# Attention's rows added to X, centred and squared tile by tile in the attention loop, with the first body's normalisation, exp and tables moved into a written-out last pair

## Chip, cores and metric

One core of a Trainium2 (trn2) chip runs the kernel. The metric is the device time of one execution in microseconds (us), as the median of several runs; the profile is of one further execution.

## What is computed

A four-layer graph network over 6250 nodes of 96 features and 100000 edges. Each layer normalises X per node, applies relu, runs its graph operation and adds the result to X. Only the seam between the first two layers matters here:

```
h = relu(layernorm(x))
x = x + h + attention(h, src, dst)     # per edge: clip(q.k), exp, weighted sum of v, divided by the sum
h = relu(layernorm(x))
x = x + softmax_conv(h, src, dst)      # needs exp(h) and h*exp(h) for every node
```

The normalisation takes a row's mean away, divides by sqrt(variance + 1e-5) and needs all 96 features of a node.

## The kernel before, in words

The 6250 nodes are 49 tiles of 128 rows (one node per partition). X, H (normalised rows) and T are [128, 49, 96] float32 in SBUF. Seven tiles make a *body*; there are seven bodies.

**Attention loop.** `attention_and_adjacency` (L1124) takes the edges of a tile in 25 groups, five groups a *step* (`CHUNK` = 5, called e or c in the code), so five steps a tile and ten a *pair* of tiles. `paired` (L1456) writes, for each engine apart, a loop over the 24 full pairs, and the last single tile (tile 48) after it. Every engine works its own instructions off in the order of the code and waits on semaphores:

- VectorE (DVE), `vector_step` (L1280), in step c: `score` (L1213, q times k, L1219) and `score_sum` (L1222, L1226) of the edges of step c - 2; then the one-hot matrices of step c, `turn_source` (L1237), `turn_destination` (L1242, two instructions, which release TensorE); in a tile's first step `factors` (L1250 to L1261); then `one_hots` (L1269, L1273); and, in a tile's last step, `invert` (L1278), the reciprocal of the softmax denominators of the tile before.
- TensorE (PE), `tensor_step` (L1389), in step c: gathers of the edges of c - 1 (`take`, L1350, `query`, L1362), `build` (L1386), then `total` (L1373), which sums the weighted values of the edges of c - 3.
- GpSimd (POOL), `gpsimd_step` (L1326), in step c: `weigh` (L1303) of the edges of c - 3, which first waits for VectorE's one-hots of c - 1; `clip` (L1298) of those of c - 2, which waits for VectorE's score sum; and right behind `invert`, once a tile, `normalize` (L1316: L1319, then L1322), which writes the tile's attention rows into `k.R` (T).
- ScalarE (ACT), `scalar_step` (L1441): copies out of PSUM (`copy_kv` L1432, `evacuate` L1405, `widen` L1422, `copy_sums` L1439) and `exponent` (L1412).

`invert` of a tile is VectorE's last instruction in the tile's border step; the next VectorE instruction is `score` of the following step. `normalize` follows `invert` on GpSimd at once, and `weigh` of the following step follows `normalize`.

**The seam.** After the loop VectorE runs `first_norm` (L1483): `add_rows` of body 0 (L1511, seven tiles in one instruction) and `Norm.center` (L308 to L312), then `variance` (L322, L324); ScalarE squares (L317), GpSimd takes the power -1/2 (L336), VectorE shrinks (L342), ScalarE takes exp (L1497). In `softmax_dense` (L1686) the other bodies follow one by one: `center` (L1770), `square`, `variance`, `power`, `shrink`, exp (L1791), `product` (L1776) and the splitting of exp(h) and h*exp(h) into two float16 parts each, in the table U: ScalarE L1793, L1795, L1797, L1799, VectorE L1782, L1784. TensorE's next phase (L1629) runs over the bodies r of U: it waits for `lo2`, the last part of body r, and for ring slot r, a DMA that SyncE issues; slot 0 is loaded before the end of the loop, the others after the last tile's `normalize`.

Of the kernel before, what the change touches and what calls it, by code (L numbers as in the profile page):

```python
# [11 lines left out]
P = 128  # L12
# [9 lines left out]
RUN = 34  # L22
# [63 lines left out]
class Beat(Sig):  # L86
# [1019 lines left out]
def attention_signals(k):  # L1106
# [11 lines left out]
    k.added = k.sig("added")  # L1118
# [5 lines left out]
def attention_and_adjacency(k, ctx):  # L1124
# [30 lines left out]
    LAG, SENT, SP_LAG = 5, 7, 9  # L1155
# [124 lines left out]
    def vector_step(X, c, first=False, chunks=CP):  # L1280
        for x, e in lagged(X, c, 2, first, chunks):
            score(x, e)
            score_sum(x, e)
        for x, e in lagged(X, c, 0, first, chunks):
            turn_source(x, e)
            turn_destination(x, e)
            if e % CHUNKS == 0:
                factors(x, e)
            one_hots(x, e)
        for x, e in lagged(X, c, LAG, first, chunks):  # L1290
            if e % CHUNKS == CHUNKS - 1:
                invert(x, e // CHUNKS)
# [148 lines left out]
    def scalar_step(X, c, first=False, chunks=CP):  # L1441
        for x, e in lagged(X, c, 4, first, chunks):
# [13 lines left out]
    def paired(eng, step, lag=LAG, meanwhile=None, until=None):  # L1456
# [3 lines left out]
        with eng.Fori(0, PAIRS - 1) as X:  # L1460
# [4 lines left out]
        for c in range(lag, until or last_chunks + lag + 1):  # L1465
            step(PAIRS - 1, c, chunks=last_chunks)
            if meanwhile and c == last_chunks:
                meanwhile()

    def vector():  # L1470
# [28 lines left out]
    norm = Norm(k)  # L1499
    vector(), gpsimd(), paired(pe, tensor_step), scalar(), paired(sp, sync_step, SP_LAG)  # L1500
# [185 lines left out]
def softmax_dense(k, ps, bank, low, Y, Ua):  # L1686
# [5 lines left out]
    with ExitStack() as ctx:  # L1692
        cols = 4 * D + 1
        U = low[:, 0:2 * TILES * cols].bitcast(F16).rearrange("p (t c) -> p t c", c=cols)
        verdict = Verdict(k, bank)
# [12 lines left out]
        def vector():  # L1708
            v.memset(U[:, :, cols - 1:cols], 1.0).then_inc(k.u_set.sem, 1)
            product(0)  # L1710
            remainders(0)
            center(1)
            norm.variance(1)
            for b in range(1, BODIES):
                if b + 1 < BODIES:
                    center(b + 1)
                norm.shrink(b)
                if b + 1 < BODIES:
                    norm.variance(b + 1)
# [7 lines left out]
            k.ln_std.base -= BODIES  # L1727
# [58 lines left out]
        def scalar():  # L1786
            for b in range(BODIES):
                t = tiles_of(b)
                if b:
                    a.wait_ge(k.ln_h.sem, k.ln_h.at(b + 1))  # L1790
                    a.activation(k.T[:, t, :], k.H[:, t, :], ACT.Exp).then_inc(k.exps.sem, 1)  # L1791
# [683 lines left out]
def gnn(nc, x_in, edges, qw, kw, vw, w1, b1, w31, b31, w32, b32, out):  # L2475
    with ExitStack() as top:
# [14 lines left out]
        k.identb = k.buf(top, "identb", [P, P], BF16)  # L2491
# [3 lines left out]
        k.tri = k.buf(top, "tri", [P, P], BF16)  # L2495
# [15 lines left out]

        with ExitStack() as ctx:
            k.kv = k.buf(ctx, "kv", [P, BTILES, 2, 2 * D], F16)
            k.slots = k.buf(ctx, "slots", [P, 4, BTILES, GROUPS], U16)
            k.rows = k.buf(ctx, "rows", [P, HOMES, CHUNK, 2, P], F16)
            k.slot_rows = flat(k.R[:])[:, -11 * P:].bitcast(F16).rearrange("p (n e) -> p n e", e=P)
            k.score_unit = k.buf(ctx, "score_unit", [P, 1], F32)
            k.v_unit = k.buf(ctx, "v_unit", [P, 1], F32)
            k.bound = k.buf(ctx, "bound", [P, 2], F32)
            with ExitStack() as c2:  # L2520
                k.edges = k.buf(c2, "edges", [P, 2, GROUPS, RUN], I32)
                k.dall = k.buf(c2, "dall", [SCAN, COLS], I32)
                constants_and_loads(k, x_in, edges, (qw, kw, vw, w1, b1, w31, b31, w32, b32))
                bucket_edges(k, c2, edges, Projection(k, c2))
            attention_and_adjacency(k, ctx)
# [3 lines left out]
        fits = dense_layers(k, out)  # L2529
# [27 lines left out]
```

## Time and profile before

| what | value |
|---|---|
| median of 3 runs | 3923.91 us (3923.82 to 3924.47) |
| profiled execution, its own time | 3923.84 us |
| its span, first to last instruction | 3921.8 us |
| mean granted TensorE clock | 0.994 of full speed |
| attention loop | about 203 to 1062 us |
| sums of the second layer (L1629) begin | 1072.12 us |

The profile names engines PE, PEld (weight loads), DVE, ACT, POOL and SP. An instruction's row has its start, its duration, engine, line and operation, and in brackets the idle time of the engine before it with what ended that.

### The profile page before, as it was taken

The page shows a single profiled execution, that of the slowest core. Times are in us where ns is not written, and L with a number is a line of the kernel's source. Part 1 is how long each engine was busy: PE and PEld are TensorE (multiplying, and loading weights), DVE is VectorE, ACT ScalarE, POOL GpSimd, SP SyncE. Part 2 cuts the span into 40 slices and gives each one's busy share as a digit, 9 for nine tenths or more (in the row PEclk, how much of TensorE's full clock was granted, in tenths as well). Part 3 has the DMA queues.
Part 4 walks back from the last instruction along what each step waited for, and adds up shares of the span by engine and source line. Part 5 has one row for each costly group of instructions (what it writes and reads, how often), then busy time and mean ns, then how long its engine had stood idle before and what let it go on. Part 6 is the DMA issues. An engine that isn't in the chain of part 4 may idle for free.

```text
span 3921.8 us, 122765 instructions
## 1 busy us (share of the span) xinstructions
PE 3832.9 (98%) x45431; PEld 3646.3 (93%) x45431; DVE 1713.3 (44%) x4298; ACT 1387.4 (35%) x4250; POOL 603.1 (15%) x728
## 2 busy tenths in 40 slices
PE   5899999999999999999999999999999998999999
PEld 4799999999856669999999999999999998999999
DVE  9999999999953324222222222222222222331211
ACT  6878888888731102221222122212221221111110
POOL 1056666666600000000000000000000000000000
PEclk9999999999999999999999999999999999999999
DMA  3089999999943334555555555555555555666675
GB/s 66 21 200 233 233 238 231 234 233 233 244 140 113 111 102 177 201 205 205 201 201 203 205 201 202 204 205 201 202 203 205 201 202 175 204 220 212 208 216 159
DMA packets 440692, 749.99 MB, mean 191 GB/s; under 512 B 200491, under 2 KB 332203, under 8 KB 440536
## 3 DMA queue, kind: packets, MB, share of 16 engines
q1 hardware_dynamic: 437738, 744.57, 61.9%
q0 software_dynamic: 1360, 2.79, 0.4%
q8 instruction: 119, 1.95, 0.2%
q10 hardware_dynamic: 1438, 0.37, 0.0%
q14 instruction: 37, 0.30, 0.0%
HBM read 621.77 MB, written 83.32 MB: 180 GB/s over the span
## 4 chain that ended last, share of the span: by engine, by line
PE 93%; DVE 5%; issue 1%; ACT 1%; DMA 0%; POOL 0%; SPq 0%; DVEq 0%; ACTq 0%; POOLq 0%
PE sum L2015 50%; PE sum L1629 20%; PE pk L1350 10%; PE pr L1373 7%; PE pq L1362 3%; PE pc L1386 2%; DVE onerank L884 1%; PE l L526 1%; DVE prodb L874 1%; DVE bt L857 1%; DVE vals L867 0%; PE l L510 0%; PE sum L1840 0%; DVE far L862 0%; DVE H L220 0%
## 5 line engine op out<-in xcount | busy, mean ns | idle before, releaser
L2015 PE MATMUL sum<-u,ring 128*128 128x192 f16 x12005 | 993.8, 246 | 0.0
L2015 PEld LDWEIGHTS sum<-u,ring 128*128 128x128 fp8e4 x12005 | 992.7, 98 | 0.3
L2015 PE MATMUL sum<-y,ring 128*128 128x192 f16 x11662 | 962.9, 246 | 0.0
L2015 PEld LDWEIGHTS sum<-y,ring 128*128 128x128 fp8e4 x11662 | 962.2, 98 | 0.0
L1629 PE MATMUL sum<-u,ring 128*128 128x385 f16 (+1 forms) x4802 | 606.5, 287 | 7.0 <-issue 4.6
L1629 PEld LDWEIGHTS sum<-u,ring 128*128 128x128 fp8e4 x4802 | 434.8, 98 | 167.9 <-issue 7.1
L2024 DVE TENSOR_TENSOR z<-lo,sum 128x96 f32<-128x96 f32 x441 | 112.2, 254 | 985.5 <-ACT lo L2039 985.2
L1350 PE MATMUL pk<-kv,hT 128*128 128x192 f16 x4900 | 486.4, 247 | 1.8 <-DVE hT L1242 1.8
L1350 PEld LDWEIGHTS pk<-kv,hT 128*128 128x128 f16 x4900 | 410.5, 99 | 2.1 <-DVE hT L1242 1.9
L1432 ACT ACTIVATE kvs<-pk 128x384 f32<-128x384 f32 x735 | 303.4, 437 | 110.8 <-PE pk L1350 95.9
L2039 ACT ACTIVATE lo<-sum 128x96 f32<-128x96 f32 x441 | 110.6, 251 | 651.6 <-PE sum L2015 651.3
L1373 PE MATMUL pr<-wv,hs_wide 128*128 128x101 f32 x2450 | 322.0, 279 | 2.0 <-POOL wv L1303 2.0
L1298 POOL TENSOR_SCALAR sc<-sc,bound 128x20 f32<-128x20 f32 x245 | 278.9, 1138 | 235.8 <-DVE sc L1226 235.8
L1373 PEld LDWEIGHTS pr<-wv,hs_wide 128*128 128x128 f32 x2450 | 293.5, 192 | 2.3 <-POOL wv L1303 2.3
L1303 POOL TENSOR_TENSOR wv<-kvs,wv 128x480 f32<-128x480 f32 x245 | 246.8, 1007 | 204.5 <-DVE hd L1273 153.8
L1629 PE MATMUL sum<-y,ring 128*128 128x192 f16 x2401 | 202.2, 246 | 0.0
L1629 PEld LDWEIGHTS sum<-y,ring 128*128 128x128 fp8e4 x2401 | 199.0, 98 | 0.1
L1405 ACT ACTIVATE row<-pc 128x512 uint16<-128x512 f32 (+1 forms) x343 | 186.0, 546 | 1.1 <-PE pc L1386 0.2
L1422 ACT ACTIVATE hs_wide<-hs 128x640 f32<-128x640 bf16 x245 | 180.0, 735 | 0.0
L1219 DVE TENSOR_TENSOR qk<-pq,kvs 128x480 f32<-128x480 f32 x245 | 160.3, 654 | 42.6 <-ACT kvs L1432 42.6
L2027 DVE SCALAR_TENSOR_TENSOR uf<-z,col_g,H 128x96 f32<-128x96 f32 x441 | 140.6, 319 | 80.2 <-DVE z L2024 80.2
L1242 DVE TENSOR_SCALAR hT<-rows,dpid 128x640 f16<-128x640 f16 x490 | 165.8, 380 | 0.0
(269 smaller groups left out, 3084.0 us busy)
## 6 DMA issues: line engine op xcount, KB each, us to landing
ring<-adjacency_t SPq DMA_DIRECT2D x490, 800.0 KB, 4.3
ring<-adjacency SPq DMA_DIRECT2D x147, 896.0 KB, 4.9
rows<-slot_rows_d SPq DMA_DIRECT2D x249, 320.0 KB, 4.0
adjacency<-row SPq DMA_DIRECT2D x49, 800.0 KB, 4.6
adjacency_t<-col SPq DMA_DIRECT2D x49, 800.0 KB, 4.6
col<-row SPq DMA_TRANSPOSE x245, 4.2
X<-H POOLq DMA_DIRECT2D x7, 336.0 KB, 5.6
X<-in_x_dram SPq DMA_DIRECT2D x6, 336.0 KB, 5.3
```

The costliest lines, as they stand in the source:

```text
L1219: v.tensor_tensor(qk[i][:].rearrange("p (g d) -> p g d", d=D), pq[i][:, 0:CHUNK * D].rearrange("p (g d) -> p g d", d=D), kv[i][:, :, 0:D], ...
L1242: t = v.tensor_scalar(halves(hT[i][:, 1 + m, :, :]), halves(rows[h][:, :, 1, :]), k.dpid[:, m:m + 1], None, ALU.is_equal)
L1298: pool.tensor_scalar(sc[i][:], sc[i][:], k.bound[:, 0:1], k.bound[:, 1:2], ALU.min, ALU.max).then_inc(k.clipped.sem, 1)
L1303: pool.tensor_tensor(wv[i][:, :, 0:D].rearrange("p g (h d) -> p g h d", d=DH), kv[i][:, :, D:2 * D].rearrange("p g (h d) -> p g h d", d=DH ...
L1350: t = pe.matmul(pk[n][:, place:place + 2 * D], hT[i][:, 1 + m, g, :], k.kv[:, 2 * (g0 + g) + m, part, :], start=m == part == 0, stop=m == ...
L1373: t = pe.matmul(pr[:, 0:AV], hs_wide[e % HOMES][:, g, :], wv[i][:, g, :], start=g0 + g == 0, stop=g0 + g == GROUPS - 1)
L1405: a.activation(flat(row[b][:, g:g + count, :]), pc[u % 2][:, 0:count * P], ACT.Copy, accum_out=rowsum[:, bass.ds(X * (2 * UP) + u, 1)]).th ...
L1422: a.activation(flat(hs_wide[e % HOMES][:]), hs[e % 2][:].rearrange("p g a t -> p (g a t)"), ACT.Copy).then_inc(k.wide.sem, 1)
L1432: a.activation(flat(kv[i][:, 2 * n:2 * n + count, :]), pk[n][:, 0:count * 2 * D], ACT.Copy).then_inc(k.kv_out.sem, 1)
L1629: t = pe.matmul(self.ps[j][:, 0:self.cols], w[:, q, (j + odd) // 2, :, (j + odd) % 2], U[:, r * RING + q, 0:self.cols], start=r == q == 0, ...
L2015: m = pe.matmul(ps[r][:, 0:2 * D], w[:, t // 2, :, t % 2], n["this"][:, t, 0:2 * D], start=t == 0, stop=t == TILES - 1)
L2027: v.scalar_tensor_tensor(uf[j][:], z[:, j, :], k.g[:, tile], flat(k.H[:, tile, :]), ALU.mult, ALU.add).then_inc(k.uf.sem, 1)
```

## The change

The rows of each tile are added to X, summed, centred and squared inside the attention loop instead of per body after it. `centre_row` puts three VectorE instructions, each waiting for the one before, at the head of the steps that follow a tile's `normalize`; `square_row` puts one ScalarE instruction, with its accumulated sum, into the step after. They work on one tile, 128x96, and address it by the loop's register. The last full pair is written out behind the loop. During the last tile GpSimd takes body 0's power, VectorE shrinks it, ScalarE takes its exp, and its product and table parts are made around the last two steps. The other bodies keep power, shrink, exp, product and splitting. Of the last tile (48) the row is centred and squared in `softmax_dense`. Table U now shares memory with the loop's table kv, and the column buffers are allocated earlier.

The core of the diff:

```diff
+    k.row_added, k.row_summed, k.row_centred, k.row_squared = (
+        BeatAgain(k, old, n, 2) for old, n in ((k.bt, GROUPS), (k.val, GROUPS), (k.prod, GROUPS), (k.before, GROUPS)))
...
     def vector_step(X, c, first=False, chunks=CP):
+        if c % CHUNKS == 0 and not first:
+            centre_row(k, X - 1, c // CHUNKS)
         for x, e in lagged(X, c, 2, first, chunks):
             score(x, e)
             score_sum(x, e)
...
     def scalar_step(X, c, first=False, chunks=CP):
+        if c % CHUNKS == 1 and not first:
+            square_row(k, X - 1, c // CHUNKS)
         for x, e in lagged(X, c, 4, first, chunks):
             if e % CHUNKS == CHUNKS - 1:
                 copy_sums(x, e)
...
-    def paired(eng, step, lag=LAG, meanwhile=None, until=None):
+    def paired(eng, step, lag=LAG, meanwhile=None, until=None, written_out=0):
 
         for c in range(lag):
             step(0, c, first=True)
-        with eng.Fori(0, PAIRS - 1) as X:
+        with eng.Fori(0, PAIRS - 1 - written_out) as X:
             for c in range(lag, CP):
                 step(X, c)
             for c in range(lag):
                 step(X + 1, c)
-        for c in range(lag, until or last_chunks + lag + 1):
+        for X in range(PAIRS - 1 - written_out, PAIRS - 1):
+            for c in range(lag, CP):
+                step(X, c)
+        for c in range(0 if written_out else lag, until or last_chunks + LAG + 1 if written_out else
+                       until or last_chunks + lag + 1):
             step(PAIRS - 1, c, chunks=last_chunks)
-            if meanwhile and c == last_chunks:
-                meanwhile()
+            if meanwhile and c in meanwhile:
+                meanwhile[c]()
...
-        paired(v, vector_step, meanwhile=first_norm, until=last_chunks + 2)
-        norm.variance(0)
-        norm.shrink(0)
+        paired(v, vector_step, lag=LAG + 1, written_out=1, until=last_chunks + 2, meanwhile={
+            SHRUNK: lambda: norm.shrink(0), last_chunks: first_product, last_chunks + 1: first_remainders})
         invert(PAIRS - 1, 0)
 
-    def first_norm():
-
-        add_rows(k, 0)
-        norm.center(0)
-
     def gpsimd():
-        paired(pool, gpsimd_step, until=last_chunks + 3)
-        norm.power(0)
-        for c in range(last_chunks + 3, last_chunks + LAG + 1):
-            gpsimd_step(PAIRS - 1, c, chunks=last_chunks)
+        paired(pool, gpsimd_step, written_out=1, meanwhile={SHRUNK - 1: lambda: power_rows(k, 0)})
 
     def scalar():
-        paired(a, scalar_step, meanwhile=lambda: norm.square(0))
+        paired(a, scalar_step, lag=LAG + 2, written_out=1, meanwhile={
+            SHRUNK + 1: first_exp, last_chunks: first_high, last_chunks + 1: first_low})
+
+    def first_product():
...
+        v.wait_ge(k.exps.sem, k.exps.at(1))
+        v.wait_ge(k.row_out[1].sem, k.row_out[1].at(PAIRS - 1, -1))
+        v.scalar_tensor_tensor(Y0, k.H[:, tiles_of(0), :], 0.25, k.T[:, tiles_of(0), :], ALU.mult,
+                               ALU.mult).then_inc(k.prods.sem, 1)
+
+    def first_remainders():
+        t = tiles_of(0)
+        v.wait_ge(k.taken.sem, k.taken.at(PAIRS - 1, 3 * last_chunks - 1))
+        v.memset(k.U[:, :, 4 * D:4 * D + 1], 1.0).then_inc(k.u_set.sem, 1)
+        v.wait_ge(k.hi.sem, k.hi.at(1))
+        v.tensor_tensor(k.T[:, t, :], k.T[:, t, :], k.U[:, t, 0:D], ALU.subtract).then_inc(k.res.sem, 1)
+        v.wait_ge(k.hi2.sem, k.hi2.at(1))
+        v.tensor_tensor(Y0, Y0, k.U[:, t, 2 * D:3 * D], ALU.subtract).then_inc(k.res2.sem, 1)
+
+    def first_exp():
+        t = tiles_of(0)
         a.wait_ge(k.ln_h.sem, k.ln_h.at(1))
-        a.activation(k.T[:, tiles_of(0), :], k.H[:, tiles_of(0), :], ACT.Exp).then_inc(k.exps.sem, 1)
+        a.activation(k.T[:, t, :], k.H[:, t, :], ACT.Exp).then_inc(k.exps.sem, 1)
+
+    def first_high():
+        t = tiles_of(0)
+        a.wait_ge(k.exps.sem, k.exps.at(1))
+        a.activation(k.U[:, t, 0:D], k.T[:, t, :], ACT.Copy).then_inc(k.hi.sem, 1)
+        a.wait_ge(k.prods.sem, k.prods.at(1))
+        a.activation(k.U[:, t, 2 * D:3 * D], Y0, ACT.Copy).then_inc(k.hi2.sem, 1)
+
+    def first_low():
+        t = tiles_of(0)
+        a.wait_ge(k.res.sem, k.res.at(1))
+        a.activation(k.U[:, t, D:2 * D], k.T[:, t, :], ACT.Copy, scale=LO)
+        a.wait_ge(k.res2.sem, k.res2.at(1))
+        a.activation(k.U[:, t, 3 * D:4 * D], Y0, ACT.Copy, scale=LO).then_inc(k.lo2.sem, 1)
...
-def add_rows(k, b):
-
-    v, t, last = k.v, tiles_of(b), RING * b + RING - 1
-    v.wait_ge(k.normed.sem, k.normed.at(last // 2, last % 2))
-    v.tensor_tensor(k.X[:, t, :], k.X[:, t, :], k.R[:, t, :], ALU.add).then_inc(k.added.sem, 1)
-    v.wait_ge(k.added.sem, k.added.at(b + 1))
+def centre_row(k, X, b):
+
+    v, tile = k.v, bass.ds(2 * X + b, 1)
+    v.wait_ge(k.normed.sem, k.normed.at(X, b))
+    k.settle(v)
+    v.tensor_tensor(flat(k.X[:, tile, :]), flat(k.X[:, tile, :]), flat(k.R[:, tile, :]), ALU.add).then_inc(k.row_added.sem, 1)
+    v.wait_ge(k.row_added.sem, k.row_added.at(X, b))
+    k.settle(v)
+    v.tensor_reduce(k.col[0][:, tile], flat(k.X[:, tile, :]), AX.X, ALU.add).then_inc(k.row_summed.sem, 1)
+    v.wait_ge(k.row_summed.sem, k.row_summed.at(X, b))
+    k.settle(v)
+    v.scalar_tensor_tensor(flat(k.H[:, tile, :]), k.col[0][:, tile].to_broadcast([P, D]), -1.0 / D, flat(k.X[:, tile, :]),
+                           ALU.mult, ALU.add).then_inc(k.row_centred.sem, 1)
+
+
+def square_row(k, X, b):
+
+    a, tile = k.a, bass.ds(2 * X + b, 1)
+    a.wait_ge(k.row_centred.sem, k.row_centred.at(X, b))
+    k.settle(a)
+    a.activation(flat(k.R[:, tile, :]), flat(k.H[:, tile, :]), ACT.Square, scale=D ** -0.5,
+                 accum_out=k.col[1][:, tile]).then_inc(k.row_squared.sem, 1)
+
+
+def power_rows(k, b):
+
+    pool, t, last = k.pool, tiles_of(b), RING * b + RING - 1
+    pool.wait_ge(k.row_squared.sem, k.row_squared.at(last // 2, last % 2))
+    pool.tensor_scalar(k.col[1][:, t], k.col[1][:, t], EPS_LN, None, ALU.add).then_inc(k.ln_vare.sem, 1)
+    pool.wait_ge(k.ln_vare.sem, k.ln_vare.at(b + 1))
+    pool.tensor_tensor(k.col[2][:, t], k.col[1][:, t], k.root[:], ALU.pow).then_inc(k.ln_rstd.sem, 1)
...
-            v.memset(U[:, :, cols - 1:cols], 1.0).then_inc(k.u_set.sem, 1)
-            product(0)
-            remainders(0)
-            center(1)
-            norm.variance(1)
             for b in range(1, BODIES):
-                if b + 1 < BODIES:
-                    center(b + 1)
+                if b == BODIES - 1:
+                    centre_row(k, *last_row)
                 norm.shrink(b)
-                if b + 1 < BODIES:
-                    norm.variance(b + 1)
                 product(b)
...
-                if b == 0:
-                    norm.square(1)
-                if b < BODIES - 2:
-                    norm.square(b + 2)
 
         def powers():
             for b in range(1, BODIES):
-                norm.power(b)
+                power_rows(k, b)
```

## Rows read from the trace of the kernel before

**Rows 1.** Loop: us; busy PE, PEld, DVE, ACT, POOL; clock, DMA, GB/s.
```profile
210.00:1050.00 840.00, 840.00 (x10807) 840.00 (x10805) 789.49 (x1923) 702.05 (x1969) 558.15 (x669) 1.00 0.92 232
```

**Rows 2.** DVE's waits in the loop, 210 to 1050: total, times, longest.
```profile
DVE qk L1219 <- ACT kvs L1432: 40.6, 96, 0.5
```

**Rows 3.** Timeline of one tile's border and the steps behind it.
```profile
1039.64 0.17 DVE L1278 RECIPROCAL rden<-rden 128x4 f32<-128x4 f32 x1
...
1040.19 0.66 DVE L1219 TENSOR_TENSOR qk<-pq,kvs 128x480 f32<-128x480 f32 x1 [0.38 <-ACT kvs L1432]
1040.58 0.35 POOL L1322 TENSOR_TENSOR T<-sums,rden 128x96 f32 x1 [0.27 <-POOL rden L1319]
...
1040.89 1.01 POOL L1303 TENSOR_TENSOR wv<-kvs,wv 128x480 f32<-128x480 f32 x1
...
1041.45 0.62 DVE L1237 TENSOR_SCALAR hT<-rows,pid 128x640 f16<-128x640 f16 x1
...
1042.00 0.68 DVE L1242 TENSOR_SCALAR hT<-rows,dpid 128x640 f16<-128x640 f16 x2
...
1044.69 1.01 POOL L1303 TENSOR_TENSOR wv<-kvs,wv 128x480 f32<-128x480 f32 x1 [2.25 <-DVE hd L1273]
...
1046.75 1.31 PE L1373 MATMUL pr<-wv,hs_wide 128*128 128x101 f32 x10
...
1054.19 0.66 DVE L1219 TENSOR_TENSOR qk<-pq,kvs 128x480 f32<-128x480 f32 x1 [0.47 <-ACT kvs L1432]
```

**Rows 4.** DVE by line in the loop: busy us, mean ns; idle before.
```profile
L1226 DVE TENSOR_REDUCE sc<-qk 128x20 f32<-128x480 f32 x240 | 156.8, 653 | 8.3
...
L1278 DVE RECIPROCAL rden<-rden 128x4 f32<-128x4 f32 x47 | 8.1, 172 | 0.0
```

**Rows 5.** Line L1237 in the whole run: ns min/median/max.
```profile
L1237 DVE TENSOR_SCALAR hT<-rows,pid x245: 376/378/718, 202.7 to 1055.5; 128x640 f16<-128x640 f16 x123
```

**Rows 6.** DVE by line, whole run: 128x96 instructions of a later loop.
```profile
L2027 DVE SCALAR_TENSOR_TENSOR uf<-z,col_g,H 128x96 f32<-128x96 f32 x441 | 140.6, 319 | 80.2 <-DVE z L2024 80.2
...
L2024 DVE TENSOR_TENSOR z<-lo,sum 128x96 f32<-128x96 f32 x441 | 112.2, 254 | 985.5 <-ACT lo L2039 985.2 <-DVE col_out L1900 0.3
```

**Rows 7.** Timeline: three DVE instructions after the loop.
```profile
1061.03 0.17 DVE L310 TENSOR_SCALAR col<-col 128x7 f32<-128x7 f32 x1
1061.23 0.86 DVE L312 TENSOR_TENSOR H<-X,col 128x672 f32<-128x672 f32 x1
...
1098.42 0.19 DVE L1539 TENSOR_REDUCE most<-odeg 128x1 f32<-128x49 f32 x1
```

**Rows 8.** Timeline: L1511 beside GpSimd; then that line, ns min/median/max.
```profile
1058.39 1.00 POOL L1303 TENSOR_TENSOR wv<-kvs,wv 128x480 f32<-128x480 f32 x1
...
1058.95 1.15 DVE L1511 TENSOR_TENSOR X<-X,T 128x672 f32<-128x672 f32 x1
...
L1511 DVE TENSOR_TENSOR X<-X,T x7: 851/851/1153, 1059.0 to 1106.0; 128x672 f32<-128x672 f32 x7
```

**Rows 9.** Timeline of the seam between loop and second layer.
```profile
1065.40 2.13 PE L1373 MATMUL pr<-wv,hs_wide 128*128 128x101 f32 x10 [1.03 <-POOL wv L1303]
...
1068.72 1.66 POOL L1319 TENSOR_SCALAR rden<-rden,v_unit 128x4 f32<-128x4 f32 x1 [0.29 <-DVE rden L1278]
...
1070.56 0.86 POOL L1322 TENSOR_TENSOR T<-sums,rden 128x96 f32<-128x96 f32 x1 [0.18 <-POOL rden L1319]
...
1072.12 10.14 PE L1629 MATMUL sum<-u,ring 128*128 128x385 f16 x49 [4.58 <-issue]
...
1076.19 1.95 POOL L336 TENSOR_TENSOR col<-col,minus_half 128x7 f32<-128x7 f32 x1 [4.77 <-DVE col L324]
...
1083.95 32.59 PE L1629 MATMUL sum<-u,ring 128*128 128x385 f16 x196 [1.69 <-ACT u L1799]
```

**Rows 10.** Stretches at the loop's end, columns as in rows 1.
```profile
1060.00:1065.00 5.00, 3.43 (x37) 3.09 (x33) 4.24 (x8) 3.37 (x10) 3.01 (x4) 1.00 1.24 212
1065.00:1070.00 5.00, 2.13 (x10) 1.88 (x10) 2.44 (x5) 2.16 (x4) 3.49 (x5) 0.58 0.79 242
```

More of the change, by code:

```diff
@@ L94, in at, with __init__ @@
         return X * self.per + (e + 1 + self.base)
+class BeatAgain(Beat):
+    def __init__(self, k, old, n, per):
+        self.sem, self.base, self.per = old.sem, n, per
+        k.sigs.append(self)
 class Kernel:
@@ L1154, in attention_and_adjacency @@
     pc = [k.bank(ctx, f"pc_{i}") for i in range(2)]
-    LAG, SENT, SP_LAG = 5, 7, 9
+    LAG, SENT, SP_LAG, SHRUNK = 5, 7, 9, 3
     last_tiles = TILES - 2 * (PAIRS - 1)
@@ L1499, in attention_and_adjacency @@
     norm = Norm(k)
+    Y0 = row[1][:].rearrange("p g e -> p (g e)")[:, 0:2 * RING * D].bitcast(F32).rearrange("p (t d) -> p t d", d=D)
     vector(), gpsimd(), paired(pe, tensor_step), scalar(), paired(sp, sync_step, SP_LAG)
@@ L1694, in softmax_dense @@
         U = low[:, 0:2 * TILES * cols].bitcast(F16).rearrange("p (t c) -> p t c", c=cols)
+        last_row = divmod(TILES - 1, 2)
         verdict = Verdict(k, bank)
@@ L1726, in vector @@
             norm.end()
-            k.ln_std.base -= BODIES
+            for s in (k.ln_sum, k.ln_mean, k.ln_cen, k.ln_sq, k.ln_var, k.ln_std):
+                s.base -= BODIES
             k.hi.base += BODIES
@@ L1786, in scalar @@
         def scalar():
-            for b in range(BODIES):
+            for b in range(1, BODIES):
                 t = tiles_of(b)
-                if b:
-                    a.wait_ge(k.ln_h.sem, k.ln_h.at(b + 1))
-                    a.activation(k.T[:, t, :], k.H[:, t, :], ACT.Exp).then_inc(k.exps.sem, 1)
+                if b == BODIES - 1:
+                    square_row(k, *last_row)
+                a.wait_ge(k.ln_h.sem, k.ln_h.at(b + 1))
+                a.activation(k.T[:, t, :], k.H[:, t, :], ACT.Exp).then_inc(k.exps.sem, 1)
                 a.wait_ge(k.exps.sem, k.exps.at(b + 1))
@@ L2237, in dense_layers @@
     with ExitStack() as ctx:
-        low = k.buf(ctx, "u1", [P, 4 * -(-TILES * (4 * D + 1) // 2)], U8)
+        low = k.tables
         Y = k.buf(ctx, "y1", [P, TILES, D], F32)
@@ L2490, in gnn @@
         k.ident = k.buf(top, "ident", [P, P], F32)
-        k.identb = k.buf(top, "identb", [P, P], BF16)
         k.count1 = k.buf(top, "count1", [P, P], BF16)
@@ L2494, in gnn @@
         k.dpid = k.buf(top, "dpid", [P, 2], F32)
-        k.tri = k.buf(top, "tri", [P, P], BF16)
         k.ones = k.buf(top, "ones", [P, P], F32)
@@ L2510, in gnn @@
         k.wl = [k.buf(top, f"wl{i}", [D + 1, D], F32) for i in range(3)]
[L2512 to L2525, printed above, removed]
@@ L2527, in gnn @@
         k.rc, k.out, k.g, k.dinv, k.dinv_out = (
             k.buf(top, x, [P, TILES], F32) for x in ("col_rc", "col_out", "col_g", "col_dinv", "col_dinv_out"))
-        fits = dense_layers(k, out)
+        with ExitStack() as both:
+            k.tables = k.buf(both, "tables", [P, BTILES * 4 * D * 2], U8)
+            with ExitStack() as ctx:
+                k.kv = k.tables[:].bitcast(F16).rearrange("p (t w d) -> p t w d", t=BTILES, w=2)
+                k.U = k.tables[:, 0:2 * TILES * (4 * D + 1)].bitcast(F16).rearrange("p (t c) -> p t c", c=4 * D + 1)
+                k.slots = k.buf(ctx, "slots", [P, 4, BTILES, GROUPS], U16)
+                k.rows = k.buf(ctx, "rows", [P, HOMES, CHUNK, 2, P], F16)
+                k.slot_rows = flat(k.R[:])[:, -11 * P:].bitcast(F16).rearrange("p (n e) -> p n e", e=P)
+                k.score_unit = k.buf(ctx, "score_unit", [P, 1], F32)
+                k.v_unit = k.buf(ctx, "v_unit", [P, 1], F32)
+                k.bound = k.buf(ctx, "bound", [P, 2], F32)
+                with ExitStack() as c2:
+                    k.identb, k.tri = k.buf(c2, "identb", [P, P], BF16), k.buf(c2, "tri", [P, P], BF16)
+                    k.edges = k.buf(c2, "edges", [P, 2, GROUPS, RUN], I32)
+                    k.dall = k.buf(c2, "dall", [SCAN, COLS], I32)
+                    constants_and_loads(k, x_in, edges, (qw, kw, vw, w1, b1, w31, b31, w32, b32))
+                    bucket_edges(k, c2, edges, Projection(k, c2))
+                attention_and_adjacency(k, ctx)
+            fits = dense_layers(k, out)
```

4 lines of the change are left out of this document (removed).

## The prediction

> **What bounds the kernel now.** I read the stretches first. In the attention loop TensorE is busy for all of 840 us; VectorE for 789.49, ScalarE for 702.05, GpSimd for 558.15 [rows 1]. So TensorE sets the pace, 840 / 240 steps = 3.50 us a step and 17.5 us a tile, but VectorE is close: its idle time is 50.5 us over 48 tiles, 1.05 us a tile. The change adds VectorE work there, so the question is how much of that idle time is real slack. The waits answer it: VectorE waits only for ScalarE's copies of k and v, 40.6 us in 96 times, twice a tile and 0.42 us each [rows 2]. That is 0.85 us a tile.
>
> Then the timeline of one tile's border [rows 3]. VectorE's reciprocal ends at 1039.81; call this R. GpSimd's normalisation ends at 1040.93 (R + 1.12) and its weighing follows with no gap, 1040.89 to 1041.90 (R + 1.08 to R + 2.09). VectorE meanwhile starts the next step's product at 1040.19 (R + 0.38). `centre_row` stands exactly there, and needs what GpSimd finishes at R + 1.12. Further down the same rows show how far TensorE is behind: the weighing that follows VectorE's one-hots ends at 1045.70, and TensorE takes its result at 1046.75. VectorE may come 1.05 us later there, no more. The last row of the group is the second of the two waits, 0.47 us, four steps on; the three steps between have none.
>
> **The change, part by part.**
>
> *Three VectorE instructions a tile.* They delay 47 tiles, the number of reciprocals in the loop window [rows 4]; of the 48th, at the loop's end, no gather follows. What the delay may use up is 0.47 us (the second wait) and the 0.24 us by which the first one-hot of the border step is drawn out beside GpSimd's weighing now, 0.62 us [rows 3] against a median of 0.378 [rows 5]; with VectorE later, that weighing is over. The first wait of 0.38 us lies in the place of the new instructions and is counted by measuring from R + 0.38.
>
> Prices. An addition of 128x96 takes 0.254 us [rows 6]. A sum over 96 columns lies between 0.19 for 49 columns [rows 7] and 0.653 for 480 [rows 4]: on that line 0.24. The third, with two tensors and a constant, lies between the 0.254 and the 0.319 of the later loop's instructions [rows 6]: 0.29. Each waits for the one before and takes its address from the loop's register. The nearest row with both is L2027, which stood 80.2 us in 441 times behind L2024: 0.18 us a gap [rows 6]. Without the register the gap between dependent instructions is 0.03 (1061.20 to 1061.23) [rows 7]; GpSimd's is 0.27 [rows 3]. I take 0.18, the row nearest in kind, and keep 0.03 and 0.27 as ends.
>
> A rule speaks for less. The Trainium skill, VectorE: DVE Perf Modes, section "The DRAIN you can't avoid", says that a semaphore between VectorE instructions costs nothing beyond the drain they pay anyway. The 0.18 us of the row disagrees for instructions addressed by a register. By the rule the two inner gaps would go, 0.36 us a tile, and the sum below would be 3993.
>
> When can the addition run? It reads X and T, both in SBUF, and GpSimd's weighing has started by then. The one row where VectorE adds two SBUF tensors beside a weighing is L1511 at 1058.95: it took 1.15 us against 0.851 for the others of its line, and ended at 1060.10, 0.71 us after the weighing ended at 1059.39 [rows 8]. That is what an addition looks like that is held until GpSimd is done. For 96 columns instead of 672, 0.851 - 0.254 = 0.60 less, so it would end 0.11 us after the weighing: R + 2.09 + 0.11 = R + 2.20. If nothing holds it, it ends at R + 1.12 + 0.18 + 0.25 = R + 1.55. I take the held one, since the row is this very pair of instructions.
>
> The next product then starts at R + 2.20 + 0.18 + 0.24 + 0.18 + 0.29 = R + 3.09, less 0.07 by which an independent instruction overlaps the one before (1042.07 against 1042.00 [rows 3]): R + 3.02, which is 2.64 us later than R + 0.38. Less 0.24 and 0.47, 1.93 us a tile are not absorbed. Times 47: **+91 us**. What queues behind the wait: VectorE's score, sum and one-hots of the step, so GpSimd's clip, ScalarE's exp and TensorE's gathers.
>
> *ScalarE's square.* ScalarE idles (840 - 702.05) / 48 = 2.9 us a tile [rows 1]. Twice the dearest 96-column VectorE instruction, 0.64 us [rows 6], bounds the square with its sum, from above. It stands one step after the centring, so it finds that done: nothing, as long as those 2.9 us last; without them 47 times up to 0.64, 30 us.
>
> *The seam.* TensorE now ends its last sums at 1067.53, starts the second layer at 1072.12, and begins body 1 at 1083.95 [rows 9]. Body 0's table is made around the last two steps after the change, so TensorE need not wait 4.6 us for it. But the product (0.9 us) and the last centring stand in front of VectorE's last score, so TensorE's last sums end about 1.3 later: start near 1068.8, and with the 10.14 us that the first 49 matmuls took, body 1 could begin near 1079. Its table: GpSimd's last normalisation ends at 1071.42 now, drawn out to 1.66 and 0.86 us beside VectorE's work (the second takes 0.35 in the loop [rows 3]); say 1071. Then the small addition and the power, up to 0.2 and 1.95, and from the end of the power to body 1's start 1083.95 - 1078.14 = 5.81: near 1079 too. So **-5 us**. Ends: -3 if the last sums slip by more, -8 if the matmuls need only 8.15 us (32.59 / 4) and the power is quick. From body 2 on, each body's chain of 5.8 is shorter than TensorE's 8.15. The shrink (0.86) and the power of body 0, once inside the last tile, lie in the same ends.
>
> *Written-out pair, shared table memory, earlier buffers, SyncE.* The same instructions and DMAs in the same order; slots 1 to 6 are still loaded behind the last normalisation. Nothing, or under 1 us either way.
>
> Sum against the profiled execution's 3923.84 us (0.07 below the median): 3923.84 + 91 - 5 = **4010**. Ends of this case: gaps of 0.03 give 1.63 a tile, 77 us, and with -8 at the seam 3993; gaps of 0.27, 0.32 for the third instruction and the 0.24 not won back give 2.38 a tile, 112 us, and with -3 at the seam 4033.
>
> **Rivals.**
>
> *The addition isn't held* (it gets in first, or the held row was something else). Then the product starts at R + 2.37, 1.99 later, 1.28 a tile, 60 us: 3979; with 0.03 us gaps 0.83 a tile, 39 us: 3958. For it: one row shows the hold, and only with 672 columns. Against: weighing starts 0.04 before the normalisation's recorded end, so it is first.
>
> *The loop hides it all: not slower.* One mechanism: VectorE's delay at the border is absorbed by its waits. It decides at 0.71 us a tile (0.47 + 0.24): up to there TensorE never runs dry, and only the seam counts, 3923.84 - 5 = 3919. For it: VectorE is busy for 94% only. Against: the wait for GpSimd alone, R + 0.38 to R + 1.12, is 0.74.
>
> *TensorE's clock falls in every tile.* In 1060 to 1065 it was busy for 3.43 of 5 us at clock 1.00, and in the next 5 us the granted clock was 0.58 [rows 10], that is mostly at 1.2 instead of 2.4 GHz. About 1.9 us of idle time a tile might do the same. Price: 49 matmuls took 10.14 instead of 8.15 us at the seam, 2.0 us a fall; 47 times, 94 us: 4104. Against: the idle time comes in two pieces with work between, and 90% of each tile stays busy.
>
> **How the numbers follow.** Held addition 55% (3985 to 4035), not held 17% (3950 to 3985), hidden 10% (3919), clock falling 10% (about 4100), the rest 8%, between these. The point is the likeliest case's, 4010. The range 3950 to 4045 holds the first two and most of the rest. A measurement of this kernel can tell about 0.2% (7.8 us) from no change. The hidden case lies at -0.12%, inside that; only a seam that gains more than 8 us is faster: faster 0.05, within 0.2% 0.10, slower 0.85.
>
> **What would show it.** Steps: TensorE with about 1.9 us idle a tile in the loop, put down to VectorE's one-hots and GpSimd's weighing; tiles 19.4 us apart; loop window about 90 us longer. Hold: the addition's row near 0.9 us, not 0.26, and its end just behind a weighing. Gaps: the sum and the third instruction 0.18 us behind the one before. Seam: L1629 starting under 2 us after the last sums, body 1 about 10 us after body 0. The prediction is wrong if TensorE stays fully busy in the loop, if the normalisation is done before VectorE asks for it, or if the clock in the loop is below 1.00.

## The result, and the profile after

The changed kernel takes 4031.42 us (median of 4, 4030.20 to 4032.03) against 3923.86 us; the ratio is 1.0275, interval 1.0263 to 1.0287. The profiled execution took 4031.41 us, 107.57 more than that of before. (Lines below are those of the changed kernel: the product is L1228, the score sum L1235, the one-hots L1246 and L1251, the reciprocal L1287, the weighing L1314, the normalisation L1330 and L1333; the three new instructions are L1555, L1558, L1561, the square L1570.)

**First the stretch of the loop** that [rows 1] shows of before. Columns: stretch, length, busy time of PE, PEld, DVE, ACT, POOL, granted clock, DMA share, GB/s.

```profile
210.00:1050.00 840.00, 756.02 (x9544) 740.11 (x9542) 745.81 (x1820) 625.14 (x1821) 468.30 (x591) 1.00 0.80 205
```

Every engine is less busy than before, TensorE by 84 us, and the clock is 1.00. So no engine is short of capacity or of clock; all wait for one chain. The waits of VectorE in the loop (from 210 to 1130; total us, times, longest) name it:

```profile
DVE X L1555 <- POOL T L1333: 62.4, 45, 1.4
DVE col L1558 <- DVE X L1555: 10.4, 45, 0.2
DVE H L1561 <- DVE col L1558: 10.2, 45, 0.2
DVE qk L1228 <- ACT kvs L1443: 4.8, 24, 0.5
DVE qk L1228 <- issue: 4.3, 23, 0.2
```

The two waits a tile for ScalarE [rows 2] are all but gone. In their place VectorE waits 1.39 us a tile for the normalisation and three times about 0.2 us in the chain that follows. Outside these it hardly rests: VectorE is now what bounds the loop. One tile's border, as a timeline (start, duration; to set beside [rows 3]):

```profile
712.44 0.16 DVE L1287 RECIPROCAL rden<-rden 128x4 f32<-128x4 f32 x1
...
713.38 0.35 POOL L1333 TENSOR_TENSOR T<-sums,rden 128x96 f32 x1 [0.27 <-POOL rden L1330]
...
713.68 1.00 POOL L1314 TENSOR_TENSOR wv<-kvs,wv 128x480 f32<-128x480 f32 x1
713.99 0.81 DVE L1555 TENSOR_TENSOR X<-X,T  x1 [1.38 <-POOL T L1333]
...
715.03 0.25 DVE L1558 TENSOR_REDUCE col<-X  x1 [0.23 <-DVE X L1555]
...
715.51 0.26 DVE L1561 SCALAR_TENSOR_TENSOR H<-col,X  x1 [0.23 <-DVE col L1558]
...
715.96 0.66 DVE L1228 TENSOR_TENSOR qk<-pq,kvs 128x480 f32<-128x480 f32 x1 [0.19 <-ACT kvs L1443]
...
717.22 0.38 DVE L1246 TENSOR_SCALAR hT<-rows,pid 128x640 f16<-128x640 f16 x1
...
718.32 0.91 PE L1361 MATMUL pk<-tables,hT 128*128 128x192 f16 x9 [1.33 <-DVE hT L1251]
```

R, the reciprocal's end, is 712.60. The weighing ends at 714.68, the addition at 714.80, 0.12 behind it and at R + 2.20. The product starts at R + 3.36, and the first one-hot ends at R + 5.00. TensorE, idle for 1.33 us until the step's one-hots were there, goes on at 718.32. Means over the loop (busy us, mean ns, idle before), and behind them the first one-hot's line in the kernel before:

```profile
L1246 DVE TENSOR_SCALAR hT<-rows,pid 128x640 f16<-128x640 f16 x233 | 105.7, 454 | 0.0
...
L1555 DVE TENSOR_TENSOR X<-X,T x45 | 38.4, 854 | 62.4 <-POOL T L1333 62.4
L1561 DVE SCALAR_TENSOR_TENSOR H<-col,X x45 | 11.6, 259 | 10.2 <-DVE col L1558 10.2
L1558 DVE TENSOR_REDUCE col<-X x45 | 11.4, 253 | 10.4 <-DVE X L1555 10.4
```

```profile
L1237 DVE TENSOR_SCALAR hT<-rows,pid 128x640 f16<-128x640 f16 x241 | 113.4, 471 | 0.0
```

TensorE's waits show two gaps a tile, one behind VectorE's one-hots, one behind ScalarE's copy of q, which stands in ScalarE's order behind an exp that came late:

```profile
PE pk L1361 <- DVE hT L1251: 60.1, 47, 1.5
PE pq L1373 <- ACT q L1428: 35.5, 47, 0.8
PE pr L1384 <- POOL wv L1314: 5.5, 2, 3.3
```

(The last row, two waits for the weighing, belongs to the loop's end.)

**How much of the time the loop holds.** From the first reciprocal to the last but one there are 47 tiles: 234.26 to 1057.14 before, 234.65 to 1170.79 after. That is 17.51 and 19.92 us a tile, 2.41 more, 113.3 in all. The whole is 107.57, so the rest of the run gained about 5.7. The seam shows where most of it comes from (the timeline that answers to [rows 9]):

```profile
1181.22 2.46 PE L1384 MATMUL pr<-wv,hs_wide 128*128 128x101 f32 x10 [2.19 <-POOL wv L1314]
...
1183.48 41.82 PE L1697 MATMUL sum<-tables,ring 128*128 128x385 f16 x245
```

After a wait of 2.19 us for the last weighing TensorE goes from its last sums into the second layer without a gap, and through five bodies without another.

### The profile page after: what moved, and what is told of

Its sections match the earlier page's. It is cut to its first block, busy times and chain, and to the rows that moved or that the text cites. A ratio compares the mean times of both kernels' runs of the same rounds, so it can differ in the third digit from the quotient of the medians.

```text
span 4029.8 us, 123326 instructions
## 1 busy us (share of the span) xinstructions
PE 3847.5 (95%) x45431; PEld 3643.4 (90%) x45431; DVE 1746.8 (43%) x4403; ACT 1387.1 (34%) x4341; POOL 574.5 (14%) x735
## 4 chain that ended last, share of the span: by engine, by line
PE 77%; DVE 10%; issue 5%; ACT 4%; POOL 3%; ACTq 0%; DVEq 0%; POOLq 0%; DMA 0%; SPq 0%
PE sum L2071 48%; PE sum L1697 20%; PE pk L1361 3%; PE pr L1384 2%; DVE qk L1228 2%; POOL sc L1309 1%; POOL wv L1314 1%; DVE hT L1251 1%; PE pq L1373 1%; DVE onerank L892 1%; ACT kvs L1443 1%; DVE sc L1235 1%; ACT hs_wide L1433 1%; PE l L534 1%; ACT row L1416 1%
## 5 line engine op out<-in xcount | busy, mean ns | idle before, releaser
L2071 PE MATMUL sum<-tables,ring 128*128 128x192 f16 x12005 | 992.6, 246 | 0.0
L2071 PEld LDWEIGHTS sum<-tables,ring 128*128 128x128 fp8e4 x12005 | 991.7, 98 | 0.2
L1697 PE MATMUL sum<-tables,ring 128*128 128x385 f16 (+1 forms) x4802 | 605.5, 287 | 0.7 <-ACT tables L2257 0.7
L1697 PEld LDWEIGHTS sum<-tables,ring 128*128 128x128 fp8e4 x4802 | 434.6, 98 | 160.8 <-issue 1.4
L1361 PE MATMUL pk<-tables,hT 128*128 128x192 f16 x4900 | 486.9, 247 | 61.9 <-DVE hT L1251 61.9
L1361 PEld LDWEIGHTS pk<-tables,hT 128*128 128x128 f16 x4900 | 406.0, 99 | 69.8 <-issue 67.7
L1443 ACT ACTIVATE kvs<-pk 128x384 f32<-128x384 f32 x735 | 284.6, 437 | 74.4 <-POOL wv L1314 39.5
L1309 POOL TENSOR_SCALAR sc<-sc,bound 128x20 f32<-128x20 f32 x245 | 248.9, 1016 | 355.8 <-DVE sc L1235 355.8
L1314 POOL TENSOR_TENSOR wv<-kvs,wv 128x480 f32<-128x480 f32 x245 | 246.9, 1008 | 178.6 <-DVE hd L1282 140.1
L1373 PE MATMUL pq<-q,hT 128*128 128x96 f16 x2450 | 145.1, 207 | 35.5 <-ACT q L1428 35.5
L1373 PEld LDWEIGHTS pq<-q,hT 128*128 128x128 f16 x2450 | 124.8, 98 | 46.1 <-ACT q L1428 46.1
```

What stands on the lines that cost most here:

```text
L1309: pool.tensor_scalar(sc[i][:], sc[i][:], k.bound[:, 0:1], k.bound[:, 1:2], ALU.min, ALU.max).then_inc(k.clipped.sem, 1)
L1314: pool.tensor_tensor(wv[i][:, :, 0:D].rearrange("p g (h d) -> p g h d", d=DH), kv[i][:, :, D:2 * D].rearrange("p g (h d) -> p g h d", d=DH ...
L1361: t = pe.matmul(pk[n][:, place:place + 2 * D], hT[i][:, 1 + m, g, :], k.kv[:, 2 * (g0 + g) + m, part, :], start=m == part == 0, stop=m == ...
L1373: t = pe.matmul(pq[i][:, g * D:(g + 1) * D], hT[i][:, 0, g, :], q2[b][:, part, :], start=part == 0, stop=part == 1)
L1443: a.activation(flat(kv[i][:, 2 * n:2 * n + count, :]), pk[n][:, 0:count * 2 * D], ACT.Copy).then_inc(k.kv_out.sem, 1)
L1697: t = pe.matmul(self.ps[j][:, 0:self.cols], w[:, q, (j + odd) // 2, :, (j + odd) % 2], U[:, r * RING + q, 0:self.cols], start=r == q == 0, ...
```

## The experiments

**Two parts of the change alone, and both together, in the kernel before.** First the wait for GpSimd, with no instruction behind it:

```diff
     def vector_step(X, c, first=False, chunks=CP):
+        if c % CHUNKS == 0 and not first:
+            v.wait_ge(k.normed.sem, k.normed.at(X - 1, c // CHUNKS))
+            k.settle(v)
```

> The kernel before, with one thing added: VectorE waits at the head of the step for GpSimd's normalisation, and does nothing with it. Theory: the product moves from 0.38 to about 1.4 us behind the reciprocal, 1.0 us later; 0.47 and 0.24 us of it are absorbed, 0.3 to 0.5 us a tile are not: 3936 to 3950 us. Rival (a wait alone hides behind TensorE): 3924 us, within 3. Rival (the wait is the whole loss): above 4000 us.

Measured: 3954.13 us, ratio 1.0079 (1.0062 to 1.0095), +30.7, just above what was expected. Its timelines of GpSimd and of VectorE (R = 705.63):

```profile
706.41 0.35 POOL L1325 TENSOR_TENSOR T<-sums,rden 128x96 f32 x1 [0.27 <-POOL rden L1322]
...
707.32 0.66 DVE L1219 TENSOR_TENSOR qk<-pq,kvs 128x480 f32<-128x480 f32 x1 [1.69 <-POOL T L1325]
...
708.59 0.38 DVE L1237 TENSOR_SCALAR hT<-rows,pid 128x640 f16<-128x640 f16 x1
```

The normalisation ends at 706.76 (R + 1.13), but the product starts only 0.56 later, at R + 1.69. A wait that has held the queue costs more than the time to its releaser. How much more depends on what stands behind it: the addition of the change, behind the same wait, starts 0.26 after the normalisation (713.73 to 713.99). In front of the product stand five more waits of its own (in `score`); that these make the difference is not tested.

Then the three instructions, chained as in the change, without the wait for GpSimd. They add X to itself into a spare tile, then sum X's row and centre it, again into spare buffers; nothing reads the results:

```diff
+    def spare_row(X, b):
+        tile = bass.ds(2 * X + b, 1)
+        k.settle(v)
+        v.tensor_tensor(sp_sum[:], flat(k.X[:, tile, :]), flat(k.X[:, tile, :]), ALU.add).then_inc(k.row_added.sem, 1)
...
     def vector_step(X, c, first=False, chunks=CP):
+        if c % CHUNKS == 0 and not first and chunks == CP:
+            spare_row(X, c // CHUNKS)
```

> The kernel before with three chained VectorE instructions of the change's forms and sizes at the head of the border step, on X and a spare buffer, not waiting for GpSimd. Theory as it stands after the first runs (from the reciprocal to the first one-hot's end the border takes 2.26 us anyway, because GpSimd's weighing holds that one-hot; beyond it only the later wait of 0.47 is free): the chain ends about 1.35 behind the reciprocal, the one-hot about 3.0, 0.3 to 0.6 us a tile are not absorbed: 3936 to 3955 us. Rival (the instructions hide): 3924 us. Rival (they are the whole loss): above 4000 us.

Measured: 3927.64 us, ratio 1.0012 (1.0002 to 1.0021), +4: the expectation was missed on the good side, since the chain ended sooner than it assumed. The timeline (R = 709.07) shows why:

```profile
708.99 0.22 DVE L1294 TENSOR_TENSOR sp_sum<-X 128x96 f32 x1
...
709.37 0.25 DVE L1297 TENSOR_REDUCE sp_one<-X 128x1 f32 x1 [0.16 <-DVE sp_sum L1294]
...
709.77 0.26 DVE L1300 SCALAR_TENSOR_TENSOR sp_sum<-sp_one,X 128x96 f32<-128x96 f32 x1 [0.15 <-DVE sp_one L1297]
709.84 0.40 POOL L1347 TENSOR_TENSOR T<-sums,rden 128x96 f32 x1 [0.27 <-POOL rden L1344]
...
710.24 1.01 POOL L1328 TENSOR_TENSOR wv<-kvs,wv 128x480 f32<-128x480 f32 x1
710.25 0.66 DVE L1230 TENSOR_TENSOR qk<-pq,kvs 128x480 f32<-128x480 f32 x1 [0.22 <-issue]
...
711.51 0.38 DVE L1248 TENSOR_SCALAR hT<-rows,pid 128x640 f16<-128x640 f16 x1
```

They run in the time in which GpSimd normalises, before its weighing, so the addition takes 0.22 us; the product starts at R + 1.18, 0.80 later than before, and the first one-hot ends at R + 2.82, only 0.56 later, since it now comes behind the weighing and is not drawn out. The second wait of a tile (0.47) takes nearly all of that. The 0.22 us in front of the product are put down to nothing that the profile shows: ScalarE's copies are not in it.

Both together, with no square and the old seam:

```diff
     def spare_row(X, b):
         tile = bass.ds(2 * X + b, 1)
+        v.wait_ge(k.normed.sem, k.normed.at(X - 1, b))
         k.settle(v)
```

> The kernel before, with the wait for GpSimd's normalisation and behind it the three chained instructions at the head of the border step (they add X to itself into a spare tile, so outputs are the reference's); no square, no changed seam. Theory: wait, three instructions and the hold behind the weighing are the whole of the loss in the loop, and ScalarE's square and the rest of the change add nothing there; the changed kernel's time without its seam gain: 4031.4 + 5.5 = 4037, 4025 to 4045. Rival one: the two parts' costs add up as measured alone (30 for the wait, 4 for the instructions): 3955 to 3962. Rival two: the square or the written-out pair carries a part of the loss: 3965 to 4020.

Measured: 4027.66 us, ratio 1.0265 (1.0248 to 1.0282), +104.1. So wait, instructions and hold make the loss of the loop, and the two parts alone (30.7 and 4) don't add up to it. The 9 us below the 4037 expected lie mostly in the gaps of the chain:

```profile
DVE sp_sum L1295 <- POOL T L1348: 64.2, 46, 1.4
...
DVE sp_sum L1301 <- DVE sp_one L1298: 7.2, 47, 0.2
DVE sp_one L1298 <- DVE sp_sum L1295: 7.1, 47, 0.2
```

Here they are 0.15 us, in the change 0.23 [waits above]: two of them, 47 times, 7.5 us. In this kernel the results, and the sum that the third instruction reads, lie at fixed addresses, in the change at addresses from the loop's register. That this is the cause is inferred: no run varies the addresses alone.

**The hold alone.** In the changed kernel GpSimd's weighing of the border step is made to wait until the addition is done:

```diff
+            if c % CHUNKS == 0 and not first:
+                pool.wait_ge(k.row_added.sem, k.row_added.at(X - 1, c // CHUNKS))
+                k.settle(pool)
```

> The changed kernel, but GpSimd's weighing at the tile's border waits until VectorE's addition is done. Theory (the addition is held until the weighing ends): the addition's row falls from 0.81 to about 0.26 us, VectorE is some 0.6 us earlier a tile, 28 us in all: 3995 to 4010 us. Rival (no hold, the addition's long row has another cause): the row stays near 0.8 us and the time near 4031 us or above, since the weighing is only delayed.

Measured: 4007.67 us, ratio 1.0215 (1.0198 to 1.0232), 24 below the change, as expected. VectorE's lines in the loop:

```profile
L1564 DVE SCALAR_TENSOR_TENSOR H<-col,X (+1 forms) x47 | 29.3, 624 | 10.6 <-DVE col L1561 10.6
L1558 DVE TENSOR_TENSOR X<-X,T (+1 forms) x47 | 12.1, 258 | 65.0 <-POOL T L1333 65.0
```

The addition falls from 0.854 to 0.258 us. But now the third instruction, which also reads two SBUF tensors, meets the weighing and takes 0.624 instead of 0.259. In the tile at 720 it ends at 722.21, again 0.12 behind the weighing (721.09 to 722.09). So the hold is real, and it was only moved. In the means the addition gives back 0.60 us and the third instruction takes 0.37 more; and behind this longer third instruction the product no longer starts 0.19 behind its end but 0.08 before it (722.13 against 722.21), which gives back 0.27. Together that is 0.50 a tile, 23.5 us of the 24.

**Later in the order.** The centring stands one step later (and the square too), so that the normalisation is done when VectorE asks:

```diff
-        if c % CHUNKS == 0 and not first:
+        if c % CHUNKS == 1 and not first:
             centre_row(k, X - 1, c // CHUNKS)
```

> The changed kernel with its three centring instructions, and ScalarE's square, each one step later in the tile. Theory (the border's wait for GpSimd's normalisation and the hold by its weighing are most of the loss): both vanish, since the normalisation is long done and the addition can start before the weighing of that step. What is left is the instructions themselves, about 1.3 us from the one-hots' end to the next product, against about 0.85 us that VectorE waited before: 0.2 to 0.5 us a tile, with the seam's gain 3925 to 3945 us. Rival (the instructions' own time and gaps are the loss, wherever they stand): above 4010 us, near the 4031 of the changed kernel.

Measured: 3971.26 us, ratio 1.0122 (1.0106 to 1.0139): neither theory. VectorE and GpSimd at the border (R = 699.47):

```profile
699.40 0.62 DVE L1228 TENSOR_TENSOR qk<-pq,kvs 128x480 f32<-128x480 f32 x1
700.06 0.65 DVE L1235 TENSOR_REDUCE sc<-qk 128x20 f32<-128x480 f32 x1
700.63 1.21 DVE L1246 TENSOR_SCALAR hT<-rows,pid 128x640 f16<-128x640 f16 x1
...
704.28 0.25 DVE L1555 TENSOR_TENSOR X<-X,T  x1
704.77 0.25 DVE L1558 TENSOR_REDUCE col<-X  x1 [0.24 <-DVE X L1555]
705.25 0.32 DVE L1561 SCALAR_TENSOR_TENSOR H<-col,X  x1 [0.23 <-DVE col L1558]
705.64 0.66 DVE L1228 TENSOR_TENSOR qk<-pq,kvs 128x480 f32<-128x480 f32 x1
```

```profile
700.65 1.00 POOL L1314 TENSOR_TENSOR wv<-kvs,wv 128x480 f32<-128x480 f32 x1
```

The wait and the addition's hold are gone. With VectorE late, though, its two waits for ScalarE are nearly gone too: the product starts 0.07 before R instead of 0.38 behind it, and gains nothing, because the first one-hot then meets the weighing and lasts 1.21 us. It ends at R + 2.37; before it was R + 2.26 [rows 3]. So for work in front of R the first of the two waits was never slack: what came earlier was held up to the weighing's end. What the chain still costs, from 704.28 to the next product at 705.64, is 1.36 a tile; with the 0.11 and less the one real slack of 0.47 that is 1.00, and 47 of them are 47 us. The whole is 47.8 us above 3923.45, but that this agrees is luck: the loop alone, measured as above from 233.93 to 1109.74, lost 52.9, and the seam gave 5 back. About 6 us are not in this account; the last step's one-hot, 0.56 us in the mean against 0.38 before, would be enough for them.

**The square twice.** The second one writes into a buffer that is idle in the loop, on 96 of the partitions:

```diff
+    if again is not None:
+        a.activation(again[0:D, 0:D], flat(k.H[0:D, tile, :]), ACT.Square, scale=D ** -0.5, accum_out=again[0:D, D:D + 1])
     a.activation(flat(k.R[:, tile, :]), flat(k.H[:, tile, :]), ACT.Square, scale=D ** -0.5,
```

> The changed kernel with ScalarE's square issued twice in each tile (the second into a buffer that is idle in the loop, 96 partitions). TensorE waits 0.76 us a tile for ScalarE's copy of q. Theory (VectorE's border sets the tile's length, ScalarE's lateness is a consequence): 4031 us, within 4. Rival (ScalarE's added work is a bound of its own): 0.4 us a tile more, 4045 to 4055 us.

Measured: 4029.90 us, ratio 1.0271 (1.0254 to 1.0288). A second square a tile moves nothing: ScalarE is no bound.

**The three instructions apart.** Each stands between one-hots of its own step (the third, fourth and fifth behind the border), so that no neighbour needs the other and the normalisation is long done; the square goes to the end of the fifth:

```diff
+            if c % CHUNKS >= 2 and not first:
+                centre_row(k, X - 1, c // CHUNKS, (c % CHUNKS - 2,))
```

> The changed kernel with the addition, the sum and the third instruction apart, one each among the one-hots of the third, fourth and fifth step after the normalisation, so that nothing waits or is held; the square at the end of the fifth. Theory (0.2 us each in a row without gaps, 0.6 against the free 0.47, and up to 0.2 where the one-hot of the last step meets the weighing): 0.1 to 0.35 us a tile, less the seam's 5.5: 3922 to 3935 us. Rival (0.85 us are free): 3918 us, within 2. Rival (VectorE has no room, each added microsecond counts): 0.75 a tile, 3950 us or more.

Measured: 3919.62 us, ratio 0.9990 (0.9981 to 1.0000). The expectation was missed on the low side, and the rival's number came out; the rival's 0.85 us of slack is not needed for it, though, as an instruction costs less than the 0.2 us assumed:

```profile
716.47 0.25 DVE L1560 TENSOR_TENSOR X<-X,T  x1
716.63 0.48 DVE L1278 TENSOR_TENSOR hs<-count,ss 128x640 bf16<-128x640 bf16 x1
```

From start to start it takes 0.16, and three of them 0.48, which the one slack of 0.47 covers. And the addition on GpSimd, in the second step, with VectorE's sum in the fourth and the third instruction in the fifth:

```diff
+        if c % CHUNKS == 1 and not first and c <= last_chunks + (CP if chunks == CP else 1):
+            centre_row(k, X - 1, c // CHUNKS, (0,), pool)
```

> As the spread version, but the addition on GpSimd behind its clip of the second step, the sum between VectorE's score sum and one-hots of the fourth, the third instruction among the one-hots of the fifth. Theory (two VectorE instructions, 0.35 to 0.4 us, fit into the free 0.47): only the seam's gain stays, 3917 to 3924 us. Rival (GpSimd's addition holds VectorE or delays the weighing): 3930 us or more.

Measured: 3918.29 us, ratio 0.9985 (0.9976 to 0.9995), 5.4 below the kernel before (3923.68 in the runs beside it), as expected. It is the lowest of the versions, 1.3 us below the spread one; below the kernel before it is by only 0.15%, with an interval that ends just under 1. The loop's stretch, first of the spread version, then of this one:

```profile
210.00:1050.00 840.00, 839.96 (x10796) 839.97 (x10797) 817.08 (x2061) 706.69 (x2061) 555.17 (x670) 1.00 0.94 232
```

```profile
210.00:1050.00 840.00, 840.00 (x10807) 840.00 (x10805) 805.98 (x2015) 714.25 (x2062) 586.65 (x716) 1.00 0.93 232
```

TensorE is back at 840 of 840 us, and VectorE's busy time of 805.98 is 16.5 above [rows 1]: 46 times two instructions of 0.16 us from start to start is 14.7, and the first one-hots' line, 481 ns in the mean against 471, adds 2.4, together about that. The work itself fits. With the loop at its old pace (47 tiles take 1.3 us longer than before in either version) only the seam is left, and it is worth the 5 us.

**One account for all.** What a tile loses can be read from one row, the end of the border's first one-hot behind R: 2.26 before, and 0.47 of any delay is slack. Worked out from the rows above:

```
version                first one-hot ends  delay - 0.47   x 47   loop alone   whole
wait alone                  R + 3.34           0.61         29       28.5       30.7
instructions alone          R + 2.82           0.09          4        2.6        4.0
wait and instructions       R + 4.84           2.11         99      102.7      104.1
change, hold moved          R + 4.57           1.84         86       88.5       84.2 with the seam's gain
change                      R + 5.00           2.27        107      113.3      107.6 with the seam's gain
```

(R + 4.84 and R + 4.57 are 712.58 - 707.74 and 723.76 - 719.19 in those kernels' timelines. "Loop alone" is by how much the 47 tiles from the first reciprocal to the last but one take longer than the 822.88 us of before.) The account is good to about 6 us; where the change's 6 are, the next section says. The slack is spent once. The wait alone uses all of it; then every further instruction counts in full, and the wait also carries the instructions from GpSimd's normalisation into its weighing. That is why 30.7 and 4.0 become 104.1 together.

## Why the prediction was right, and where it missed

The direction, the chain and the likeliest case (the held addition) were right. The sum, 4010, was 21 us low.

- **The border's wait and the hold: right.** The addition ends at R + 2.20 in the tile shown, the number forecast, and at R + 2.24 in the mean, so the exact hundredth is luck; its row is 0.854 us against "near 0.9". The Trainium skill, SBUF — State Buffer, section "Who interferes with whom", says that a VectorE instruction with two inputs in SBUF contends with a GpSimd instruction that reads SBUF, and that the one which issues first goes on to its end. The rows agree: the addition (0.854 against 0.258 us) and the third instruction (0.624 against 0.259) each end 0.12 behind the weighing, and the sum, with one input, took 0.25 even where a weighing ran beside it (at 721.08 with the hold moved).
- **The gaps: mis-sized.** "I take 0.18" was 0.23, twice a tile: 0.10. The sum (0.25) and the third instruction (0.26) together came 0.02 below their prices.
- **The product behind the chain: the step that failed.** It was to start 0.07 before the third instruction's end, as "an independent instruction overlaps the one before". It starts 0.19 behind: 0.26 a tile, 12 us. The row of before that the overlap was taken from has 0.62 us of work in front and no wait that held the queue. Here the instruction in front is short and itself came out of a wait: from the third's start to the product's are 0.45 us, from the sum's to the third's 0.48. Where the third was drawn out to 0.65, in the kernel with the hold moved, the product did start 0.08 before its end (722.13 against 722.21). A short instruction alone does not make the gap: with the three apart, the one-hot behind the addition of 0.25 us starts 0.09 before its end (716.63 against 716.72). So the gap shows where a short instruction follows a wait that held the queue, and a longer instruction covers it. That the queue works off the product's own five waits in this time is a guess; they were not taken apart.
- **The 0.24 won back: mis-sized.** The border's one-hot does shrink to 0.38. But the last step's one-hot now meets the weighing: in the mean over the tiles the border's fell from 0.66 to 0.38 us and the last step's rose from 0.38 to 0.57, which the sum had left out. The line's mean fell only from 471 to 454 ns, which is 5 x 0.017 = 0.09 a tile, so 0.15 less.

Together 0.10 - 0.02 + 0.26 + 0.15 = 0.49 on top of 1.93 gives 2.42 a tile, against 2.41 measured. The product's start was forecast at R + 3.02 and lies at R + 3.36.

- **The slack: right in size.** 0.47 a tile. The prediction counted the first wait only "by measuring from R + 0.38", which holds for work that stands in that gap; the kernel with the centring later showed that for work in front of R it is worth nothing.
- **The rule against the sum.** The Trainium skill, VectorE: DVE Perf Modes, section "The DRAIN you can't avoid", says that a semaphore between VectorE instructions costs nothing extra. The trace disagrees for these short instructions: 10.4 and 10.2 us in 45 times, 0.23 each, and 0.15 in the kernels with fixed result addresses. The 3993 that the prediction worked out by this rule is further off than its own sum.
- **ScalarE's square: right**, at nothing, though TensorE's second gap of 0.8 us, behind ScalarE's copy of q, was not foreseen. It is the same delay seen one engine on: the kernel with the wait alone has it without any square, 20.1 us in 47 times. GpSimd's weighing, which the prediction named as TensorE's second wait, held it only at the loop's end.
- **The seam: right in size, with two misses that cancel.** Forecast -5; 5.7 by the trace for all that lies behind the loop, and 5.4 for the whole of the version with the addition on GpSimd, whose loop keeps its pace. The last sums end 12.89 behind the last but one reciprocal (1183.68 - 1170.79) against 10.39 before, 2.5 later and not 1.3. But the first 49 matmuls of the second layer, from 1183.48 to 1192.88, take 9.40, not 10.14, and start before the last sums end. So body 1 follows 22 us behind that reciprocal, against 26.8 before, and 22 is what the forecast of 1079 comes to (1079 - 1057.14). That the misses cancel is luck.
- **The rivals.** "The addition isn't held" falls with its row of 0.854. "The loop hides it all" falls here, but it is what happens once the three instructions stand apart. The clock rival falls with 1.00 in the loop.

## What to carry to other kernels

Slack that two parts of a change draw on is spent once: a wait that uses it up makes every instruction behind it cost its full time, so price the parts of a change together, at the place where they stand. An idle gap counts as slack for a delay only if closing it lets the work behind it end earlier; here the work behind the first gap was held to another engine's end in any case. Short dependent instructions belong apart, among independent work that covers the gaps between them: the same three instructions cost the loop 113 us in a row behind a wait and 1.3 one by one.

## What the runs showed of the hardware

- A product that waited for GpSimd started 0.56 us behind the end of the instruction that released it (706.76 to 707.32), and an addition behind the same wait 0.26 (713.73 to 713.99), while a product that finds its data ready overlaps the instruction in front by up to 0.08 (722.13 against 722.21).
- A one-hot, with one tensor as input and one value a partition, is drawn out by GpSimd's weighing as the two-input addition is: 0.378 to 1.21 us, to 0.19 behind the weighing's end. By the profile's starts it began 0.02 before the weighing (700.63 and 700.65), and it was still the one that was held. Moving one instruction away from the weighing moved the hold to the next one.
- A gap between dependent instructions of 96 columns was 0.23 us where the result's address comes from a register, and 0.15 where it is fixed; that the address is the cause is inferred.
